# Layer 0 of a four-layer network: the next group's preparation spread over the four steps of a group, with two slots for its tiles, one PV bank, and normalisation one batch later

## The edit

The preparation of the next group is put in other steps: the columns of the adjacency are counted, floated and multiplied first, then its rows; self features are made in step 1 in place of step 2, keys in step 2, one query product in step 2 and the other in step 3, the transposed sums and the masks in step 3. The multiplication of the columns on POOL is cut into two halves, in steps 0 and 1. The tiles SFT, QT0 and SFREP have two slots, for even and odd groups. The value products come one step later. Banks: PV uses bank 2 only, bank 7 takes keys, turned self features and turned sums, bank 1 self features and queries. Normalisation, the addition of the branches and the final addition each come one batch later, which makes one more step at the end. The loop's body holds two groups in place of one.

```diff
-        SFT = XM[:, 1, :]
-        QT0 = XH[:, :, :, :].rearrange("p r b f -> p r (b f)")
-        SFREP = TKf[:, n2:n2 + GB * 6 * NGT].rearrange("p (b r m) -> p b r m", b=GB, r=6)
+        SFT = [XM[:, 1, :], YG[:, :]]
+        QT0 = [XH[:, :, :, :].rearrange("p r b f -> p r (b f)"),
+               K3f[:, 0:2 * GT].rearrange("p (r t) -> p r t", r=2)]
+        n3 = GB * 6 * NGT
+        SFREP = [t.rearrange("p (b r m) -> p b r m", b=GB, r=6)
+                 for t in (TKf[:, n2:n2 + n3], K3f[:, 2 * GT:2 * GT + n3])]
...
+                    step(g, j, g)
+            with eng.Fori(1, NG // 2 - 1) as i:
+                for p in range(2):
+                    for j in range(GB):
+                        step(i * 2 + p, j, p)
+            for g in range(NG - 2, NG + 1):
                 for j in range(GB):
-                    step(g, j)
-            for g in range(NG - 1, NG + 1):
-                for j in range(GB):
-                    step(g, j)
+                    step(g, j, g % 2)
+            step(NG + 1, 0, 1)
+
+        def next_in_graph(g, n=1):
+
+            return not isinstance(g, int) or g + n < NG
...
+                    sp.wait_ge(a_f, 2 * g - 1)
+                    sp.wait_ge(a_sum, 4 * g - 3)
+                for j in range(GB):
+                    sp.dma_start(ADJ1[32 * j:32 * j + NGT, :, :], adj[GB * g + j, 0:NGT, :, :]).then_inc(a1_in, 16)
...
+                if i == 2:
+                    pool.wait_ge(a_f, 2 * (g + 1))
                     pool.tensor_tensor(PR0[:, :, :, :].rearrange("p b m l -> p (b m) l"),
                                        PR0[:, :, :, :].rearrange("p b m l -> p (b m) l"),
                                        wr.to_broadcast([128, GB * NGT, NL]), ALU.mult).then_inc(a_prod, 1)
                 else:
-                    pool.tensor_tensor(PR1[:, :, :], PR1[:, :, :], wr.to_broadcast([128, S, NL]),
-                                       ALU.mult).then_inc(a_prod, 1)
+                    pool.wait_ge(a_f, 2 * g + 1)
+                    part = PR1[:, 64 * i:64 * i + 64, :]
...
-            def graph_pool(g, j):
-                more = not isinstance(g, int) or g + 1 < NG
+            def graph_pool(g, j, p):
                 if in_graph(g, j):
                     if j < GB - 1:
                         key_block(g, j + 1)
+                    elif next_in_graph(g):
+                        key_block(g + 1, 0)
                     subtract_max(g, j)
-                    if more and j < 2:
+                    if next_in_graph(g) and j < 3:
                         adj_product(g + 1, j)
-                    if more and j == 1:
-                        query_terms(g + 1)
-                    if more and j == 3:
-                        key_block(g + 1, 0)
-                if in_graph(*ago(g, j, 3)):
-                    add_branches(*ago(g, j, 3))
-
-            adj_product(0, 0)
-            adj_product(0, 1)
+                    if next_in_graph(g, 2) and j == 3:
+                        query_terms(g + 2)
+                    if isinstance(g, int) and g == 0 and j == 0:
+                        query_terms(1)
+                if in_graph(*ago(g, j, 4)):
+                    add_branches(*ago(g, j, 4))
...
-            def copy_sf(g):
+            def copy_sf(g, p):
                 act.wait_ge(sf0, g + 1)
-                need(act, v0p, 3 * g)
-                act.activation(SFT[:, :], bank(0), ACT.Identity, bias=c("l0_self")).then_inc(sf0c, 1)
-                act.activation(SFREP[:, :, :, :],
-                               bank(0).rearrange("p (b t) -> p b t", b=GB)[:, :, 0:NGT].unsqueeze(2)
+                need(act, v0p, 3 * (g - 1))
+                act.activation(SFT[p], bank(1), ACT.Identity, bias=c("l0_self")).then_inc(sf0c, 1)
...
-            def copy_q(g):
-                for d in range(2):
-                    act.wait_ge(q0p, 2 * g + d + 1)
-                    if not isinstance(g, int) or g:
-                        act.wait_ge(sc0, GB * g)
-                    act.activation(QT0[:, d, :], bank(d), ACT.Identity,
-                                   bias=CS[:, d:d + 1], scale=8 ** -0.5).then_inc(q0c, 1)
+            def copy_q(g, p, d):
+                act.wait_ge(q0p, 2 * g + d + 1)
+                need(act, sc0, GB * (g - 1))
+                act.activation(QT0[p][:, d, :], bank(1), ACT.Identity,
+                               bias=CS[:, d:d + 1], scale=8 ** -0.5).then_inc(q0c, 1)
...
-            def graph_act(g, j):
-                more = not isinstance(g, int) or g + 1 < NG
+            def graph_act(g, j, p):
+                more = in_graph(g, j) and next_in_graph(g)
+                if more and j == 0:
+                    adj_float(g + 1, 0)
                 if in_graph(*ago(g, j, 2)):
                     copy_wt(*ago(g, j, 2))
+                if more and j == 0:
+                    copy_xt(g + 1)
                 if in_graph(g, j):
-                    if more:
-                        if j == 0:
-                            adj_float(g + 1)
-                            copy_xt(g + 1)
-                        if j == 3:
-                            copy_k(g + 1)
-                            copy_q(g + 1)
                     exp0(g, j)
-                    if more and j == 2:
-                        copy_sf(g + 1)
+                if more and j == 1:
+                    adj_float(g + 1, 1)
+                    copy_sf(g + 1, 1 - p)
+                if more and j == 2:
+                    copy_k(g + 1)
+                if more and j >= 2:
+                    copy_q(g + 1, 1 - p, j - 2)
...
-                o = bank((2, 7)[j % 2], 0, 288).rearrange("p (i c) -> p i c", c=9)
+                o = bank(2, 0, 288).rearrange("p (i c) -> p i c", c=9)
...
-            def graph_dve(g, j):
+            def graph_dve(g, j, p):
                 here = in_graph(g, j)
-                more = here and (not isinstance(g, int) or g + 1 < NG)
+                more = here and next_in_graph(g)
                 if here:
                     scores0(g, j)
                 if in_graph(*ago(g, j, 4)):
-                    finish0(*ago(g, j, 4))
+                    normalise0(*ago(g, j, 4))
                 if here:
                     max0(g, j)
-                    if j < 3:
-                        block_values(g, j)
-                    if j == 1:
-                        copy_self(g)
+                if here and j > 0:
+                    block_values(g, j - 1)
+                if here and j == 1:
+                    copy_self(g)
+                if j == 0 and isinstance(g, int) and g == 0:
+                    nonzero(False)
                 if more:
                     if j < 2:
                         adj_count(g + 1, j)
-                    if j == 0 and isinstance(g, int) and g == 0:
-                        nonzero(False)
-                    if j == 1:
-                        adj_weighted(g + 1, 0)
-                    if j == 2:
-                        adj_weighted(g + 1, 1)
+                    else:
+                        adj_weighted(g + 1, j - 2)
+                    if j == 3:
                         adj_masks(g + 1)
-                if in_graph(*ago(g, j, 3)):
-                    normalise0(*ago(g, j, 3))
+                if in_graph(*ago(g, j, 5)):
+                    finish0(*ago(g, j, 5))
...
             def self_features(g):
                 pe.wait_ge(xt0c, g + 1)
                 pe.wait_ge(qn, g + 1)
-                need(pe, v0c, 3 * g)
-                pe.matmul(bank(0), w("l0_self_x"), XT[:, :], start=True, stop=False, skip_group_check=True)
+                pe.matmul(bank(1), w("l0_self_x"), XT[:, :], start=True, stop=False, skip_group_check=True)
                 for j in range(GB):
-                    last = pe.matmul(bank(0, S * j, S * j + S), QN[:, j, :], ident[:, :], start=False,
+                    last = pe.matmul(bank(1, S * j, S * j + S), QN[:, j, :], ident[:, :], start=False,
...
             def turn_adj(g):
-                pe.wait_ge(a_sum, 4 * (g + 1))
-                pe.wait_ge(xt0c, g + 1)
+                pe.wait_ge(a_sum, 4 * g + 3)
+                pe.wait_ge(kv0c, 2 * (g + 1))
+                for i in range(2):
+                    last = pe.transpose(bank(7, 128 * i, 128 * i + 128), SUM1[:, i, :], ident[:, :])
+                last.then_inc(a_t, 1)
...
-                need(pe, on0, b - 1)
+                need(pe, on0, b)
                 for i, (h0, n) in enumerate(BLOCKS):
                     k = NGT * n
-                    last = pe.matmul(bank((2, 7)[j % 2], 9 * h0, 9 * (h0 + n)), WT[0:k, j % 2, i, :],
+                    last = pe.matmul(bank(2, 9 * h0, 9 * (h0 + n)), WT[0:k, j % 2, i, :],
...
-            def graph_pe(g, j):
+            def graph_pe(g, j, p):
                 here = in_graph(g, j)
-                more = here and (not isinstance(g, int) or g + 1 < NG)
+                more = here and next_in_graph(g)
                 if here:
-                    graph_scores(g, j)
```

(142 more changed lines are left out.)

25 lines of the change are left out of this document (12 added, 13 removed).

## The program it belongs to

```python
def _gat_attention(self_feat, cond_adj, label_bias, Wq, bq, Wk, bk, Wout, bout):
    kv = self_feat[:, :20]
    qh = (self_feat @ Wq.T + bq).reshape(B, N, 16, 8)
    kh = (kv @ Wk.T + bk).reshape(B, 20, 16, 8)
    aff = jnp.einsum('bnhd,bmhd->bnhm', qh, kh) * (1.0 / np.sqrt(8))
    aff = jnp.where(cond_adj[:, :, None, :] > 0, aff, NEG) + label_bias[:, :, None, :]
    w = jax.nn.softmax(aff, axis=-1)
    out_t = jnp.einsum('bnhm,bmf->bnhf', w, kv)
    return (jnp.einsum('bnhf,hgf->bnhg', out_t, Wout) + bout.reshape(16, 8)).reshape(B, N, F)

# v: x; q: the condition; adj: (32, 128, 128, 11) int32
q_exp = jnp.where((v.sum(-1) == 0)[..., None], 0.0, q[:, None, :])
self_feat = jnp.concatenate([v, q_exp], axis=-1) @ W_self.T + b_self
output = self_feat
for d in range(2):
    A = adj_f if d == 0 else jnp.swapaxes(adj_f, 1, 2)
    A = A[:, :, :20, :]
    output = output + _gat_attention(self_feat, A.sum(-1), A @ w_bias + b_bias, ...)
x = v + jax.nn.relu(output)
```

## Where the time went without the edit

| what | value |
|---|---|
| time, median of 3 runs | 1143.14 us (1143.12 to 1146.12) |
| profiled execution, its own time | 1142.46 us |
| its span in the trace | 1140.7 us |
| PE busy | 858.5 us (75%) |
| DVE busy | 648.1 us (57%) |
| ACT busy | 551.6 us (48%) |
| POOL busy | 349.1 us (31%) |

### Its profile

One profiled execution on the slowest core, in us unless ns is written; L12 is line 12 of the kernel. 1 busy time (PEld: TensorE's weight loads), 2 busy tenths in 40 slices (PEclk: granted clock), 3 DMA queues, 4 the chain that ended last, 5 costly groups with the idle time before them and its releaser, 6 DMA issues.

```text
span 1140.7 us, 24684 instructions
## 1 busy us (share of the span) xinstructions
PE 858.5 (75%) x8231; PEld 555.4 (49%) x8264; DVE 648.1 (57%) x1809; ACT 551.6 (48%) x1202; POOL 349.1 (31%) x514
## 2 busy tenths in 40 slices
PE   2377666668646999999788673899966748887887
PEld 2255555557422555555433341666654526665332
DVE  4366666666844665655431385788849836665310
ACT  1244333334541555455455482667745735554654
POOL 4255556555760111111210282000014832222200
PEclk9988888889785999999799895999985969999999
DMA  8411111100275444440000067554200486540000
GB/s 221 139 42 42 32 41 41 41 0 1 59 201 101 82 82 78 80 68 13 1 1 1 0 187 161 98 90 101 47 2 1 156 201 145 132 104 11 19 28 28
DMA packets 50838, 82.07 MB, mean 72 GB/s; under 512 B 9186, under 2 KB 40818, under 8 KB 46002
## 3 DMA queue, kind: packets, MB, share of 16 engines
q1 hardware_dynamic: 50738, 80.75, 30.6%
HBM read 58.90 MB, written 21.02 MB: 70 GB/s over the span
## 4 chain that ended last, share of the span: by engine, by line
PE 49%; DVE 14%; issue 13%; POOL 8%; DMA 6%; ACT 5%; SPq 3%; DVEq 1%; ACTq 0%; POOLq 0%
PE P L1602 7%; PE P L1518 5%; PE P L1689 5%; PE P L1682 5%; PE P L1546 4%; DMA TKf<-parts_k_l 4%; DVE M L1222 3%; PE P L1588 3%; PE P L1539 3%; DVE XH L1183 3%; PE P L1512 3%; DVE STATS L1171 2%; PE P L1586 2%; PE P L1575 2%; PE P L1615 2%
## 5 line engine op out<-in xcount | busy, mean ns | idle before, releaser
L1222 DVE TENSOR_REDUCE M<-P 128x4 f32<-128x512 f32 x320 | 209.0, 687 | 151.6 <-PE P L1518 149.1
L883 ACT ACTIVATE PROB<-P 128x512 f32<-128x512 f32 x320 | 181.9, 592 | 69.5 <-PE P L1546 65.7
L702 POOL COPY HID<-VALL 128x144 f32<-128x144 f32 (+3 forms) x96 | 30.0, 315 | 416.7 <-PE P L1602 416.5
L1518 PE MATMUL P<-TKf,TQf 48*128 48x128 bf16 (+1 forms) x1280 | 82.2, 233 | 41.0 <-DMA TKf<-parts_k_l 21.7
L1518 PEld LDWEIGHTS P<-TKf,TQf 48*128 48x128 bf16 (+1 forms) x1280 | 50.3, 101 | 93.3 <-issue 56.9
L829 ACT ACTIVATE XM<-P,V 128x128 f32<-128x128 f32 x192 | 72.2, 461 | 48.5 <-PE P L1460 48.5
L1602 PE MATMUL P<-PROB,HID 128*32 128x128 f32 x2560 | 91.5, 280 | 0.0
L1278 DVE TENSOR_TENSOR X<-P,X 128x512 f32 (+1 forms) x24 | 16.5, 689 | 127.0 <-PE P L1671 125.5
L1546 PE MATMUL P<-TQf,TKf 50*128 50x128 bf16 (+1 forms) x1280 | 78.3, 223 | 6.0 <-DMA TQf<-MT 4.7
L1460 PE MATMUL P<-ident,XH 128*128 128x128 f32 x192 | 38.7, 336 | 51.1 <-DVE XH L1183 51.1
L913 ACT ACTIVATE YG<-P 128x512 f32<-128x512 f32 (+1 forms) x96 | 50.6, 527 | 48.1 <-PE P L1602 48.0
(11 more groups left out here) (176 smaller groups left out, 1772.9 us busy)
## 6 DMA issues: line engine op xcount, KB each, us to landing
parts_q_l<-Q3f SPq DMA_DIRECT2D x32, 192.0 KB, 3.3
parts_k_l<-K3f SPq DMA_DIRECT2D x32, 192.0 KB, 3.4
TQf<-parts_q_l SPq DMA_DIRECT2D x32, 192.0 KB
TKf<-parts_k_l SPq DMA_DIRECT2D x32, 192.0 KB
TQf<-parts_q_l SPq DMA_DIRECT2D x40, 128.0 KB
TKf<-parts_k_l SPq DMA_DIRECT2D x40, 128.0 KB
XH<-gate_rows SPq DMA_DIRECT2D x16, 256.0 KB, 4.6
TKf<-in_adj SPq DMA_DIRECT2D x32, 110.0 KB, 3.0
```

What stands on the lines that cost most here:

```text
L883: act.activation(PROB[:, r, l.first[j]:l.first[j] + 4, :].rearrange("p h q -> p (h q)"), bank(2 + j % 2), ACT.Exp).then_inc(ex, 1)
L1222: dve.tensor_reduce(M[:, r, l.first[j]:l.first[j] + 4], bank(j % 2).rearrange("p (h k) -> p h k", h=4), AX.X, ALU.max, negate=True).then_i ...
L1518: last = pe.matmul(bank(j % 2, 128 * i, 128 * i + 128), TQ[lo:lo + l.rows, r, h % 8, tok], TK[lo:lo + l.rows, r, h % 8, tok], start=not l. ...
```

## Measured

The kernel now needs 3.1% less time.

| | before | changed kernel |
|---|---|---|
| time | 1143.13 us | 1107.2 us (1106.5 and 1107.9) |
| ratio to before, 95% interval | | 0.9686 (0.9641 to 0.9732) |
| profiled execution, span | 1142.46, 1140.7 us | 1107.94, 1106.2 us |
| first matmul of layer 1 in the trace | 296.94 us | 261.51 us |

A forecast was written before the change was run, and what follows sets the result against it. Order, not a full engine, bounded layer 0; afterwards PE's 21.0 us a group plus 3 us of handovers would remain. Seven groups save 49 us and the drain returns 1: 1143 - 49 + 1 = 1095 us, range 1082 to 1112.

The forecast's parts named there:

- The wait for the sum, 7.4 us of PE in step 2: Layer 0, step 2: PE stands 7.37 us for the weighted adjacency sum; the change was to take that wait off the path.
- The second slots: Layer 0 preparation: second slots were to let the new queries be copied while the old are read; no size of their own.
- A group of 24 us: Layer 0: a group was to take 24 us, 7 us less than the 31.08 us measured before.
- handovers: Between steps of a layer 0 group: 3 us a group, about 0.75 us a step, estimated from a 1.05 us wait.
- PE's term: Layer 0: PE's busy time in a group, 21.0 us, scaled from 20.29 us in a 30 us window.
- 49: Layer 0: the gain in us from seven groups that prepare a successor, each 7 us shorter.
- The ends: End of layer 0: a longer drain was to give back about 1 us; no cost was named for the start.
- The strongest way to a slower time: Layer 0: single PV bank ties PV to normalisation, each step has a query-like hop; group 34.7 us, 1169 us; slower 0.04.

## Afterwards

### Why the prediction was right, and where its steps missed

The prediction was 1095 us (1082 to 1112), faster; the kernel took 1107.2 us, 35 us less than before.

**What paid.** PE's preparation of the next group no longer stands behind what DVE makes. Before, the transposed adjacency sums came first, the self features behind them in order, and the keys went into the bank from which DVE still read the sums for the masks; the self features shared a bank with the value products that DVE copies. In the changed kernel keys and queries come ahead of the sums and the self features have another bank. Two runs put back one of these ties each, in the changed kernel with the self features in step 2 and the keys and both queries in step 3 as before the change, which took 1096 to 1106 us. With the keys behind the transposed sums and the masks again, and DVE's last weighted sum and masks at the head of that step, the gain was gone: 1138 to 1145 us, 0.994 (0.985 to 1.002) of the kernel before, and layer 0 ended at 286.6 us in the trace in place of 237.3 (288.0 in the kernel before). With the self features back in the bank of the value products and behind them, it took 1118 to 1129 us, about 20 us more, of which the trace shows only a part as the wait for the value copy. The waits act together, so these prices don't add up. Keys and sums share bank 7 with and without that tie, so it is the order that was varied; what the keys' new bank is worth by itself is not shown.

The Trainium skill (Perfetto Trace Analysis, Matmuls) says that independent matmul groups should go through different PSUM banks, so that the evacuation of one overlaps the matmuls of the next. The trace agrees: with keys and sums in one bank and the sums first, PE stood 2.3 to 3.4 us in each of seven groups for DVE's masks.

**The wait for the sum, 7.4 us of PE in step 2: right as the place, wrong as a wait that can simply be taken off.** The prediction had it gone because the sums get a step more and the self features come before them. Those two moves alone, in the kernel before, made it slower, 1173 and 1183 us; with the query term on POOL earlier as well it took 1151 and 1160 us, step 2 shorter by 2.9 us and step 3 longer by 3.3. PE then waited 4.8 us for DVE's value copy and 2.0 us for the masks. So the wait went to the next readers of the shared banks; the keys' place ahead of the sums and the self features' own bank, which the two runs above price, are not among the prediction's reasons.

**The second slots, which in the prediction let the new queries be copied while the old ones are read, and the spread over the four steps: not what paid.** With one slot for self features and queries the changed kernel took 1105 to 1113 us, no change. With self features, keys and queries back in steps 2 and 3 it took 1096 to 1106 us, no slower, and in its trace layer 0 ended 15.4 us earlier: PE no longer waited for the last copy of the queries, and its clock was 0.92 to 1.00 from the second group on in place of 0.78 to 0.98. With DVE's reductions and POOL's products packed as before too, it stayed at 1101 and 1102 us.

**The later normalisation: not in the sum.** Alone, in the kernel before, it gave 13 us (1130 in one execution, and layer 1 started 14.3 us earlier in its trace): DVE normalises where it had stood for POOL's addition, is earlier with the adjacency sum, and PE waits 5.5 us for that sum in place of 7.4. Taken out of the changed kernel it was worth 0 to 10 us.

**A group of 24 us, 21.0 of PE and 3 of handovers: right on average, and in part by luck.** The seven groups average 24.3 us. They are two kinds: the first two take 21.1 and 21.8 us with PE's clock at 0.92 and 0.98, the other five 24.9 to 26.1 us with 0.78 to 0.82. The handovers were sized about right: from the second group on PE is idle 2.2 to 3.2 us in a group, but 1.8 to 2.1 us of that is one wait, for the last copy of the queries, and not 0.75 us in each step. PE's term was taken as fixed and is not: with the same instructions PE is busy 18.7 us in the second group and 22.7 to 23.5 us in the five behind it, so misses to both sides cancel in the average. The groups before were 30.6 us on average, not 31.1, since the first took 28.0; so seven groups gave 44.1 us, not 49.

**The ends: the term that missed most.** The prediction took 1 us for a longer drain and nothing else at the ends; they cost 8.65 us. The drain proper, behind the last scores, was sized right: 0.7 us, in which each PV product waits 0.3 to 1.0 us for the normalisation that frees the one bank. But the last group took 3.1 us more ahead of that, with PE busy 13.3 us at a clock of 0.77 where it had been busy 10.9 us at 1.00. The start cost 4.85 us, nearly all of it in three items: 1.35 us are a later query term; 0.9 us are the second query's wait for the copy of the first, since the two share a bank; and 2.5 us are products at half speed (the keys took 1.15 us in place of 0.67, the two queries 4.03 us in place of 1.99). With 44.1 - 8.65 in place of 49 - 1 the sum gives 1107.7 us.

**The strongest way to a slower time** was that the single PV bank ties PV to the normalisation in every step, for 1169 us. PV does wait, up to 1 us in a step, but the groups stayed at 24 us on average.

### What to carry to other kernels

A wait that ends last in a step names one link; before moving it, follow what the same products wait for next, since on engines that run in order the wait may only move on (here two steps of 14.8 and 7.3 us became 11.9 and 10.6 us). Look at which PSUM banks the preparation shares with a slower reader, and give the products that others wait for a bank, and a place in the order, where they stand behind no such reader. Price the two ends of a pipeline on their own: here they took back 8.7 of 44 us.

### What the runs showed of the hardware

TensorE's granted clock differed between groups of the same work. In the changed kernel the group from 74.54 us ran at 0.98 with PE busy 18.67 us; the later ones at 0.78 to 0.82 with the same instructions and 22.7 to 23.5 us; single blocks took double, as a PV product at 124.73 us (2.75 us against 1.43), behind a start at which PE had waited 2.1 us. With PE's wait at the start of a group gone, in the kernel with self features, keys and queries back in steps 2 and 3, the clock was 0.92 to 1.00 and PE busy 19.0 to 20.4 us from the second group on; in two groups with a 3.35 us wait each, keys behind masks, it was 0.79 and 0.80 and 24 us. But with the normalisation put back at its old place, a group with a 2.49 us wait in it, for a copy of the self features, ran at 0.97 (PE busy 18.58 us). The two levels are 1.2 and 2.4 GHz. So a wait of 2 to 3 us often stood beside slower products and not always; no run changed the clock alone, and that the waits cause the fall is not shown.

The Trainium skill (TensorE: Matmul & The Clock Gate, HAM oscillation) tells of a kernel in which PE waited for a DMA again and again, fell back to the lower clock in the wait and started the next matmuls slow. The half-speed blocks behind the 3.35 us wait look like it; the group at 0.97 with its 2.49 us wait does not, and in the kernel with self features, keys and queries back in steps 2 and 3 a block of self features ran at half speed (1.91 us) with no wait right before it.
